# Two-sided channel mix of a 2048 x 2048 map: turned results on all 128 partitions, products of 64 columns in pairs

## The chip, the cores and the metric

One Trainium2 chip, one core of it. The time is the device time of one launch in microseconds, from the first to the last instruction and what lies around it; before the change it is 2727.19 us, the median of 3 runs (2725.29 to 2729.96). Inputs and outputs lie in HBM.

## The reference

The input x is (1, 16, 2048, 2048) in float32. It is normalised over 8 groups of 2 channels, goes through a permutation-equivariant layer, and is added to the result:

```python
def _gn(v, G=8, eps=1e-5):
    ...
    return ((g - m) / jnp.sqrt(s + eps)).reshape(v.shape)
# for each of 15 set partitions of (row in, column in, row out, column out):
#   Yi = einsum(X, weights[i], eye / ones) / denom     (16 x 16 channels)
x = x + _L0_conv_ref(_gn(x), L0_conv_weights, L0_conv_bias)
```

Two of the 15 terms read every element: one takes x[c, i, j] to out[o, i, j], the other takes x[c, j, i] to out[o, i, j], the transposed map. All others are sums over a row, a column, the diagonal or everything; they give a term per output row, one per output column, one for the diagonal and a constant. So the work is: a first pass over x for the sums, and a second pass in which each output element is a 16-channel mix of x at (i, j) and of x at (j, i), with a term per row and a term per column added.

## The kernel before

**First pass** (up to about 650 us). SyncE loads 256 tiles of 128 rows x 2048 columns (1 MB each) into a ring of 8. DVE and ScalarE take row statistics, TensorE adds up the columns (L493: the weights have 32 columns, and four such products stand side by side on output partitions 0, 32, 64 and 96). Then tables are made: `per_row`, `along` (the term per column), `on_diag`, and the mixing matrix `mix`.

**Second pass.** The map is cut into 8 x 8 blocks of 256 x 256. 28 pair blocks p = 0 to 27 handle block (r, s) together with its mirror (s, r); 8 diagonal blocks follow. A block has 8 units (k = 0 to 7) of 8 row steps, or 2048 columns of the working tiles; a partition stands for one channel and one of four row quarters (16 x 4 = 64). For a unit:

- SyncE loads four DMAs of 128 KB from block (r, s) as it lies (`load_rows`, L265) into partitions 0 to 63 of `mixed_in`, in one of 4 slots. Its loop (L314 to L326) waits until unit k is mixed and then loads unit k + 4.
- ScalarE's queue loads the mirror block (s, r) as 16 DMAs of 256 KB, one a channel (`load_strips`, L269), into partitions 64 to 127 of `turned`, which has two buffers; a block's strips are asked for in six bursts (`STRIPS_NEXT`, `STRIPS_LATE`), up to two blocks ahead.
- DVE transposes 64 partitions x 2048 from `turned` into partitions 64 to 127 of `mixed_in` (L637, `turn`, four units ahead: `LEAD`).
- TensorE multiplies all 128 partitions by the 128 x 128 matrix `mix` (L545: four products of 512 columns; a float32 product is two instructions in the trace, so eight) into 4 of the 8 PSUM banks, and adds the term per column by four bf16 products (L551). Partitions 64 to 127 of the result are the direct result for (r, s), 0 to 63 the result for the mirror block, still turned.
- ScalarE moves the four banks to `result` in 8 pieces of 128 x 256 and adds the term per row as bias (L460). It waits first until the store that used the slot has landed (L454).
- DVE transposes partitions 0 to 63 of `result` back (L736, `turn_back`, 64 x 2048) into `turned`. DVE's order is turn_back(k), turn(k + 4), turn_back(k + 1), and so on (`finish_block`, L745).
- GpSimd issues the stores in order: at the start of block p it waits until all of block p - 1 is turned back (L361), then by turns two channels of that block (`store_channels`, L348, 256 KB each) and the four DMAs of one unit of block p (`store_unit`, L344, 128 KB each).

On a diagonal block the turned result is computed too and not used; DVE adds the diagonal term (L721, L729) in place of turn_back, and only the direct result is stored. Strips of block 1 go to the buffer that the first pass's ring and the tables use, so SyncE waits for the tables (L310, L311) before it loads them (L312), and comes to the loop of L314 only then.

A pair block moves 16.78 MB (4.19 MB read twice, written twice), a diagonal block 12.58 MB (no second write).

## Time and profile before

| | us |
|---|---|
| median of the runs | 2727.19 |
| the profiled execution | 2733.36 |
| its span, first to last instruction | 2731.7 |
| first pass and tables | to about 700 |
| pair blocks, 59.3 each | about 700 to 2352 |
| diagonal blocks | 2352 to the end |

Busy times in the rows below are unions of an engine's instructions; the mean of one is longer than its share where instructions overlap (TensorE, ScalarE). "DMA share" counts how long packets were under way against 16 engines, so it can pass 1. PEclk is the granted TensorE clock as a share of 2.4 GHz.

### The profile page before, as it was taken

The numbers are of one execution on the slowest core, as the hardware profiler recorded it, in microseconds if no ns is written. First come the engines' busy times: TensorE is split into PE (matmuls) and PEld (weight loads), VectorE is DVE, ScalarE is ACT, GpSimd is POOL, SyncE is SP. The second block draws the span as 40 slices with busy tenths as digits, with TensorE's granted clock in tenths as the row PEclk, the third lists the DMA queues.
The fourth block names the chain that finished last, engine by engine and source line by source line (L and its number), as shares of the span: only waits on it lengthen the run. The fifth ranks groups of instructions, "written<-read, shape, count | busy, mean of one in ns | idle before, by whom it ended". The sixth has DMA issues, their size and how long they took to land.

```text
span 2731.7 us, 30119 instructions
## 1 busy us (share of the span) xinstructions
PE 1912.7 (70%) x5594; PEld 649.4 (24%) x5594; DVE 2397.0 (88%) x2102; ACT 1292.6 (47%) x2840; POOL 871.9 (32%) x1604
## 2 busy tenths in 40 slices
PE   5666666666576766767666776676767677768777
PEld 0000000001232222222222222222222223223333
DVE  7777777775799999999999999999999999958675
ACT  4666566664243444443444434344444444446455
POOL 0000000000143444444344444444444434534344
PEclk7666666667799899898999889999998998989999
DMA  9999999999699999999999999999999999999996
GB/s 403 421 421 422 421 421 422 422 421 259 135 294 264 294 287 277 304 283 280 275 284 301 255 307 253 310 282 285 289 286 270 286 291 281 277 267 316 257 299 194
DMA packets 451883, 840.86 MB, mean 308 GB/s; under 512 B 58382, under 2 KB 353294, under 8 KB 418958
## 3 DMA queue, kind: packets, MB, share of 16 engines
q1 hardware_dynamic: 211600, 428.21, 46.8%
q0 software_dynamic: 91136, 268.54, 32.0%
q10 hardware_dynamic: 148990, 142.68, 20.8%
q14 instruction: 139, 1.14, 0.1%
q8 instruction: 18, 0.29, 0.0%
HBM read 570.75 MB, written 268.44 MB: 307 GB/s over the span
## 4 chain that ended last, share of the span: by engine, by line
DVE 36%; issue 22%; DMA 22%; ACT 8%; PE 8%; SPq 2%; ACTq 1%; POOL 0%; DVEq 0%; POOLq 0%
DVE turned L736 23%; DMA turned<-in_x 17%; DVE mixed_in L637 12%; ACT mixed_in L409 7%; PE psum L545 6%; DMA mixed_in<-in_x 4%; PE psum L551 1%; SPq L265 1%; SPq L269 1%; DMA out<-result 1%; ACT result L460 1%; ACT mixed_in L404 1%; ACTq L394 0%; ACTq L269 0%; POOL out L348 0%
## 5 line engine op out<-in xcount | busy, mean ns | idle before, releaser
L545 PE MATMUL psum<-mixed_in,mix 128*128 128x512 f32 x2304 | 1222.5, 680 | 561.2 <-DVE mixed_in L637 443.0
L460 ACT ACTIVATE result<-psum,per_row_now 128x256 f32<-128x256 f32 x2304 | 868.0, 490 | 1009.1 <-PE psum L551 554.8
L637 DVE STREAM_TRANSPOSE mixed_in<-turned 64x2048 f32<-64x2048 f32 x288 | 1055.5, 3665 | 53.2 <-DMA turned<-in_x 29.0
L344 POOL DMA_DIRECT2D out<-result x1152 | 610.7, 531 | 1402.6 <-ACT result L460 1085.5
L736 DVE STREAM_TRANSPOSE turned<-result 64x2048 f32<-64x2048 f32 x224 | 827.4, 3694 | 24.5 <-ACT result L460 17.6
L545 PEld LDWEIGHTS psum<-mixed_in,mix 128*128 128x128 f32 x2304 | 477.3, 216 | 1197.3 <-issue 628.3
L493 PE MATMUL psum<-turned,result 128*32 128x512 f32 x2048 | 421.7, 912 | 220.6 <-DMA turned<-in_x 220.6
L348 POOL DMA_DIRECT2D out<-turned x448 | 261.2, 583 | 449.0 <-DVE turned L736 380.7
L592 DVE BATCH_NORM_STATS2 result<-turned 128x6 f32<-128x512 f32 x640 | 394.7, 679 | 0.0
L551 PE MATMUL psum<-along_now,spread 96*128 96x512 bf16 x1152 | 297.0, 379 | 6.9 <-ACT along_now L437 6.9
L404 ACT ACTIVATE mixed_in<-turned 128x2048 bf16<-128x2048 f32 x96 | 183.3, 1910 | 230.5 <-DMA turned<-in_x 230.5
L588 DVE SCALAR_TENSOR_TENSOR result<-turned,result 128x128 f32<-128x128 f32 x256 | 71.9, 281 | 156.5 <-DMA turned<-in_x 156.2
L409 ACT ACTIVATE mixed_in<-turned,result 128x2048 bf16<-128x2048 f32 x96 | 191.1, 1992 | 1.0
L493 PEld LDWEIGHTS psum<-turned,result 128*32 128x32 f32 x2048 | 48.1, 129 | 594.0 <-DMA turned<-in_x 592.1
L551 PEld LDWEIGHTS psum<-along_now,spread 96*128 96x128 bf16 x1152 | 112.0, 97 | 245.2 <-issue 168.5
L436 ACT COPY per_row_now<-per_row 128x64 f32 (+1 forms) x36 | 8.8, 245 | 148.8 <-issue 75.2
L721 DVE TENSOR_TENSOR diag_add<-on_diag,mask 64x32 f32<-64x32 f32 x64 | 10.2, 159 | 55.4 <-ACT result L460 55.2
L598 DVE BATCH_NORM_AGGREGATE result<-result 128x2 f32<-128x24 f32 x160 | 23.8, 215 | 0.0
L588 DVE DVE_READ_ACCUMULATOR result<-turned,result 128x1 f32 x256 | 21.1, 82 | 0.0
L404 ACT ACTIVATION_READ_ACCUMULATOR mixed_in<-turned 128x1 f32 x96 | 17.9, 187 | 0.0
L409 ACT ACTIVATION_READ_ACCUMULATOR mixed_in<-turned,result 128x1 f32 x96 | 17.9, 186 | 0.0
L729 DVE TENSOR_TENSOR result<-result,diag_add 64x32 f32<-64x32 f32 x64 | 13.4, 210 | 2.2
(94 smaller groups left out, 113.8 us busy)
## 6 DMA issues: line engine op xcount, KB each, us to landing
turned<-in_x SPq DMA_DIRECT2D x256, 1024.0 KB, 14.3
mixed_in<-in_x SPq DMA_DIRECT2D x1152, 128.0 KB, 9.6
out<-result POOLq DMA_DIRECT2D x1152, 128.0 KB, 8.4
turned<-in_x ACTq DMA_DIRECT2D x544, 256.0 KB, 10.8
out<-turned POOLq DMA_DIRECT2D x448, 256.0 KB, 9.6
turned<-in_x SPq DMA_DIRECT2D x32, 256.0 KB, 12.0
result<-in_weights ACTq DMA_DIRECT2D x31, 1.0 KB, 5.8
result<-in_consts SPq DMA_DIRECT2D x1, 290.5 KB, 5.2
```

The lines of the kernel that those rows point to most:

```text
L344: pool.dma_start(unit_rows(out, at_block, k, rr), unit_slot(result, UPPER, k, rr)).then_inc(direct_stored[k % SLOTS_IN], 16)
L348: pool.dma_start(channel_dram(out, at_block, c), channel_side(LOWER, par, c)).then_inc(turned_stored[par], 16)
L404: nc.scalar.activation(act_junk[:, n, :], tiles[:, k, :], ACT.Identity, accum_out=act_sums[:, 0, n:n + 1]).then_inc(sums_made, 1)
L409: nc.scalar.activation(act_junk[:, N_ACT + n, :], tiles[:, k, :], ACT.Square, bias=act_means[:, n:n + 1], scale=-1.0, accum_out=act_sums[: ...
L460: one = nc.scalar.activation(result[:, lo:lo + B], banks[:, m, :], ACT.Identity, bias=per_row_now[:, par, k * M_UNIT + m:k * M_UNIT + m + 1])
L493: one = nc.tensor.matmul(psum[32 * j:32 * j + 32, 4, :], const["pick"][:, c:c + 32], tiles[:, g % RING1, j * BANK:(j + 1) * BANK], start=F ...
L545: nc.tensor.matmul(banks[j], mix[:, :], mixed_flat[:, lo:lo + BANK], start=True, stop=False, skip_group_check=True)
L551: one = nc.tensor.matmul(banks[j], spread[0:VP, :], along_now[:, par, :].unsqueeze(1).to_broadcast([VP, units_m, B]), start=False, stop=Tr ...
L588: one = v.scalar_tensor_tensor(dve_junk[:, k, :], tiles[:, k, g * P:(g + 1) * P], 1.0, const["eye"], ALU.mult, ALU.mult, accum_out=ring_di ...
L592: one = v.bn_stats(chunk_stats[:, k, j, :], tiles[:, k, j * BANK:(j + 1) * BANK])
L637: v.transpose(unit_side(mixed_flat, UPPER, k), unit_strips(UPPER, par, k)).then_inc(turned_ready, 1)
L736: return v.transpose(unit_strips(LOWER, par, k), unit_side(result, LOWER, k))
```

## The change

The turned result leaves the shared product. TensorE now makes two kinds of products, each with 64 columns of weights, issued as pairs whose outputs go to partitions 0 to 63 (side 0) and 64 to 127 (side 1) of the same bank. For a unit's turned result, side 0 gets the first 128 columns of the 256, side 1 the other 128: 128 partitions x 1024 in two banks instead of 64 x 2048. For the direct result, side 0 is the even unit and side 1 the odd one, so it comes once for two units (a piece, j = 0 to 3) in banks 4 to 7. Banks 0, 1 hold even units' turned result, 2, 3 odd units'.

ScalarE moves the turned result of even units (8 pieces of 128 x 128) and every direct result (8 pieces of 128 x 256 for two units). DVE moves the turned result of odd units in one `tensor_tensor` of 128 x 1024 from PSUM. `turn_back` is 128 x 1024. Each channel's turned store becomes two DMAs of 128 KB. SyncE waits for `mixed_d`, once a piece, and then loads two units. Even and odd blocks swap which half of the partitions holds the direct input, so `strips_in` needs one buffer where `turned` had two, and no longer shares its place with the ring: the strips of block 1 are asked for without the wait for the tables. Diagonal blocks have no turned product and no turned eviction. Tables are laid out for both halves; a block's terms are copied by three small ScalarE copies, formerly two.

```diff
 # SyncE
             for k in range(SLOTS_IN):
-                for rr in range(Q):
-                    load_rows(sp, first, k, rr)
-            sp.wait_ge(tables_summed, 1)
-            sp.wait_ge(along_ready, 4)
+                load_rows(sp, first, 0, k)
             load_strips(sp, block_of(1, False), 1, range(C))
...
-                for k in range(UNITS - SLOTS_IN if last else UNITS):
-                    sp.wait_ge(mixed, unit_mixed[k])
+                for j in range(PIECES - 2 if last else PIECES):
+                    sp.wait_ge(mixed_d, piece_mixed[j])
+                    for k in (2 * j + SLOTS_IN, 2 * j + 1 + SLOTS_IN):
...
 # GpSimd
                 for c in cs:
-                    pool.dma_start(channel_dram(out, at_block, c), channel_side(LOWER, par, c)).then_inc(turned_stored[par], 16)
+                    for side in range(2):
+                        pool.dma_start(strip_rows(out, at_block, c, side * P, P), strip_out(par, c, side)).then_inc(turned_stored[par], 16)
...
-                    pool.wait_ge(evacuated, p * UNITS + (k + 1 + FREE))
+                    if k % 2 == 0:
+                        pool.wait_ge(evicted_d, p * PIECES + (k // 2 + 2))
                     store_unit(here, k)
...
 # ScalarE
+            def evict_turned(p, par, k):
+                act.wait_ge(mixed_t, p * UNITS + (k + 1))
+                wait_if(act, taken, p * UNITS + (k + 1 - SLOTS_IN))
+                to = t_slot(k).rearrange("p (m s) -> p m s", s=P)
+                for m in range(M_UNIT):
+                    one = nc.scalar.activation(to[:, m, :], t_banks(k)[:, m, :], ACT.Identity,
+                                               bias=row_t_now[:, par, k * M_UNIT + m:k * M_UNIT + m + 1])
+                one.then_inc(evicted_t[k % 2], 1)
+
+            def evict_direct(p, par, j):
+                act.wait_ge(mixed_d, p * PIECES + (j + 1))
+                for slot in (2 * j % SLOTS_IN, (2 * j + 1) % SLOTS_IN):
+                    wait_if(act, direct_stored[slot], p * (2 * UNIT_DMAS) + (j // 2) * UNIT_DMAS)
...
 # TensorE
+            def mix_turned(p, par, k):
+                weights_now = mix[:, H:P] if par else mix[:, 0:H]
...
+                pe.wait_ge(evicted_t[k % 2], p * PIECES + (k // 2 + 1))
+                tiles_now = [(2 * (k % 2) + t, t, side) for t in range(2) for side in range(2)]
+                for bank, t, side in tiles_now:
+                    nc.tensor.matmul(psum[side * H:(side + 1) * H, bank, :], weights_now,
+                                     rows[:, 4 * t:4 * t + 4, side * P:(side + 1) * P],
+                                     start=True, stop=False, skip_group_check=True)
...
+            def mix_direct(p, par, j):
+                weights_now = mix[:, 0:H] if par else mix[:, H:P]
+                pe.wait_ge(evicted_d, p * PIECES + (j + 1))
+                tiles_now = [(4 + t, t, side) for t in range(4) for side in range(2)]
...
+                    if not diag:
+                        mix_turned(p, par, k)
+                    if k % 2 == 1:
+                        mix_direct(p, par, k // 2)
...
 # DVE
                 if k % 2 == 0 and piece_freed:
-                    dve.wait_ge(mixed, p * UNITS + k - 2)
+                    dve.wait_ge(mixed_d, p * PIECES + (k // 2 - 1))
...
+            def evict_turned(p, par, k):
+                dve.wait_ge(mixed_t, p * UNITS + (k + 1))
+                wait_if(dve, taken, p * UNITS + (k + 1 - SLOTS_IN))
+                dve.wait_ge(bias_ready, p * 3 + 3)
+                v.tensor_tensor(t_slot(k).rearrange("p (m s) -> p m s", s=P), t_banks(k),
+                                row_t_now[:, par, k * M_UNIT:(k + 1) * M_UNIT].unsqueeze(2).to_broadcast([P, M_UNIT, P]),
+                                ALU.add).then_inc(evicted_t[k % 2], 1)
+
             def finish_block(p, par, stored):
                 for k in range(UNITS):
+                    if k % 2 == 1:
+                        evict_turned(p, par, k)
                     turn_back(p, par, k, stored).then_inc(taken, 1)
                     ahead(p, par, k, False)
```

## Rows read from the trace of the kernel before

**Rows 1.** The page, part 2: busy tenths in 40 slices of 68 us.

```profile
DVE  7777777775799999999999999999999999958675
DMA  9999999999699999999999999999999999999996
GB/s 403 421 421 422 421 421 422 422 421 259 135 294 264 294 287 277 304 283 280 275 284 301 255 307 253 310 282 285 289 286 270 286 291 281 277 267 316 257 299 194
```

**Rows 2.** Windows: start:end length, busy PE, PEld, DVE, ACT, POOL; clock, DMA share, GB/s.

```profile
672.00:700.00 28.00, 21.13 (x45) 8.27 (x44) 26.62 (x34) 5.71 (x16) 0.00 (x0) 0.74 0.15 29
810.00:2352.00 1542.00, 1089.78 (x2500) 431.37 (x2499) 1528.99 (x417) 638.83 (x1718) 683.74 (x1248) 0.90 1.02 284
1700.30:1759.50 59.20, 41.61 (x97) 16.53 (x96) 58.70 (x17) 23.88 (x65) 26.32 (x48) 0.88 1.05 319
2410.00:2675.00 265.00, 223.44 (x579) 94.57 (x578) 189.66 (x145) 147.69 (x397) 102.40 (x194) 0.95 1.02 283
```

**Rows 3.** Groups by line: operation, shapes, count; busy us, mean ns; idle before.

```profile
L637 DVE STREAM_TRANSPOSE mixed_in<-turned 64x2048 f32<-64x2048 f32 x288 | 1055.5, 3665 | 53.2 <-DMA turned<-in_x 29.0 <-PE psum L551 17.1
L460 ACT ACTIVATE result<-psum,per_row_now 128x256 f32<-128x256 f32 x2304 | 868.0, 490 | 1009.1 <-PE psum L551 554.8 <-issue 375.9 <-DMA out<-result 53.9
L736 DVE STREAM_TRANSPOSE turned<-result 64x2048 f32<-64x2048 f32 x224 | 827.4, 3694 | 24.5 <-ACT result L460 17.6
```

**Rows 4.** Waits in the pair stage (810 to 2352 us): total, times, longest.

```profile
POOL out L348 <- DVE turned L736: 353.3, 26, 14.4
...
PE psum L545 <- DMA mixed_in<-in_x: 22.8, 7, 5.8
```

**Rows 5.** Groups by line: small DVE operations of the tables, and GpSimd's issues.

```profile
L344 POOL DMA_DIRECT2D out<-result x1152 | 610.7, 531 | 1402.6 <-ACT result L460 1085.5 <-DVE result L729 172.1 <-issue 47.5
L348 POOL DMA_DIRECT2D out<-turned x448 | 261.2, 583 | 449.0 <-DVE turned L736 380.7 <-issue 36.1
...
L712 DVE TENSOR_SCALAR on_diag<-psum,small 64x512 f32<-64x512 f32 x1 | 0.8, 756 | 0.0
L711 DVE TENSOR_SCALAR per_row<-psum,small 128x512 f32<-128x512 f32 x1 | 0.8, 751 | 0.0
```

**Rows 6.** Timeline: one tile of L493, then two units of L545 and one L551.

```profile
299.52 1.07 PE L493 MATMUL psum<-turned,result 128*32 128x512 f32 x8 [0.96 <-DMA turned<-in_x]
...
999.60 3.70 PE L545 MATMUL psum<-mixed_in,mix 128*128 128x512 f32 x8 [2.87 <-DVE mixed_in L637]
1003.14 1.03 PE L551 MATMUL psum<-along_now,spread 96*128 96x512 bf16 x4
1006.99 5.40 PE L545 MATMUL psum<-mixed_in,mix 128*128 128x512 f32 x8 [2.83 <-DVE mixed_in L637]
```

**Rows 7.** Chain that ended last, 701 to 743 us: start, length, what.

```profile
701.49 0.46 SPq L269
...
723.05 0.61 SPq L265
...
726.98 10.05 DMA mixed_in<-in_x
737.26 5.90 PE psum L545 x8
```

**Rows 8.** DVE's timeline in the first pair block.

```profile
747.12 3.77 DVE L736 STREAM_TRANSPOSE turned<-result 64x2048 f32<-64x2048 f32 x1 [17.12 <-ACT result L460]
```

**Rows 9.** DMA issues in the pair stage: count, KB each, median us to landing.

```profile
turned<-in_x ACTq DMA_DIRECT2D x419, 256.0 KB, 10.6
mixed_in<-in_x SPq DMA_DIRECT2D x837, 128.0 KB, 9.9
```

**Rows 10.** SyncE's direct loads in the pair stage: ns of one issue, min/median/max.

```profile
L265 SPq DMA_DIRECT2D mixed_in<-in_x x832: 553/562/3430, 813.1 to 2350.4; - x167
```

**Rows 11.** Chain in the diagonal stage: the longest and shortest wait for loads there.

```profile
2475.68 14.57 DMA mixed_in<-in_x
...
2519.30 23.18 DMA mixed_in<-in_x
```

**Rows 12.** Timelines of the end: DVE's last transpose, ScalarE's last eviction.

```profile
2703.94 3.75 DVE L637 STREAM_TRANSPOSE mixed_in<-turned 64x2048 f32<-64x2048 f32 x1
...
2717.21 3.02 ACT L460 ACTIVATE result<-psum,per_row_now 128x256 f32<-128x256 f32 x8 [1.28 <-PE psum L551]
```

More of the change, by code:

```diff
@@ L231, in channel_side, with direct_half @@
[L231 to L237 removed]
+            return t[c, bass.ds(s * B + s0, rows), bass.ds(r * B, B)].rearrange("(b s) r -> s b r", s=32)
+        def direct_half(par):
+            return UPPER if par else LOWER
@@ new lines, in mix_direct @@
+            def mix_direct(p, par, j):
+                weights_now = mix[:, 0:H] if par else mix[:, H:P]
+                pe.wait_ge(evicted_d, p * PIECES + (j + 1))
+                tiles_now = [(4 + t, t, side) for t in range(4) for side in range(2)]
+                for bank, t, side in tiles_now:
+                    lo = unit_cols(2 * j + side) + t * BANK
+                    nc.tensor.matmul(psum[side * H:(side + 1) * H, bank, :], weights_now, mixed_flat[:, lo:lo + BANK],
+                                     start=True, stop=False, skip_group_check=True)
+                if j == 0:
+                    pe.wait_ge(bias_ready, p * 3 + 3)
+                for bank, t, side in tiles_now:
+                    one = nc.tensor.matmul(psum[side * H:(side + 1) * H, bank, :], spread[0:VP, H:P],
+                                           along_now[:, par, :].unsqueeze(1).to_broadcast([VP, 2, B]),
+                                           start=False, stop=True, skip_group_check=True)
+                one.then_inc(mixed_d, 1)
```

267 lines of the change are left out of this document (144 added, 123 removed).

## Prediction, made before the changed kernel had run

> **What bounds the kernel now.** I read the 40 slices first [rows 1]. Two stages show: up to slice 9 the first pass at 421 GB/s, from slice 11 on the second pass at 250 to 316 GB/s, with the DMA engines at 9 tenths in both and DVE at 9 from slice 13 to slice 33. The windows by stage [rows 2] put numbers on the second pass. In the pair stage DVE is busy 1528.99 of 1542 us, 99.2%; TensorE 71%, ScalarE 41%. The DMA share is 1.02 at 284 GB/s. So two resources look full, and the question is which one sets the pace. The groups [rows 3] say what DVE does: per pair block 8 transposes in at 3.665 us and 8 back at 3.694, together 58.9 us of the 59.3 that a block takes (16.78 MB at 283 GB/s). Their idle time over the whole run is 53.2 and 24.5 us, none of it in the steady pair stage. The waits there [rows 4] agree: TensorE waits for loads 22.8 us in 26 blocks, and GpSimd waits for the last turn_back before it may store on (353.3 us in 26 times, 13.6 each). DVE is the bound of the pair stage. The DMA engines are close behind: their packets are under way all the time, and the one stage in which DVE is not full tells what they can do. In the diagonal stage [rows 2] DVE is busy 72%, yet the traffic is 283 GB/s, the same as before, and the share 1.02. A single pair block reached 319 GB/s [rows 2], so 284 is no hard ceiling, but nothing shows it exceeded for long.
>
> **DVE's work.** The transposes in stay. turn_back goes from 64 x 2048 to 128 x 1024 elements. No row shows a transpose on 128 partitions; two table operations of 512 columns took 756 ns on 64 partitions and 751 ns on 128 [rows 5], so DVE's time goes by columns and I take half, 1.85 us (bounds 1.85 and 3.69). The added eviction of an odd unit is 128 x 1024 from PSUM: twice the 751 ns is 1.50, less if part of that is a fixed cost; I take 1.4. Per pair block: 8 x 3.67 + 8 x 1.85 + 4 x 1.4 = 49.8 us, 9.5 less than now. If turn_back did not shorten at all it would be 64.5 us, and the change would lose 5 us a block; the two rows speak against it. In 28 blocks DVE gives up 28 x 9.5 = 266 us. That is the most there is, and it comes only if nothing else is late.
>
> **What is late next.** GpSimd issues 32 unit stores at 0.53 us and now 32 channel stores in place of 16 at 0.58 [rows 5]: 32 x 0.53 + 32 x 0.58 = 35.5 us at most of a block, hidden. ScalarE loses half of the turned evictions and keeps as many pieces of 256 columns for two units as it had for one; it was busy 41% and stays below that plus its queue's issues, hidden. TensorE has the same column work if two products of a pair run side by side, twice the work if not. The trace shows the case for four: the eight instructions of a tile of L493, four products of 32 columns each in two passes, took 1.07 us, while eight instructions of L545 took 3.70 [rows 6]. So products on different output partitions of a bank overlap here, and I take two for the time of one: 8 x (3.70 + 1.03) = 37.8 us a block, hidden under 59. The Trainium skill, "TensorE: Matmul & The Clock Gate", section "Measured speedup vs the span model", gives less than full overlap (three column tiles ran 2.38 times as fast, not 3). By that rule a block would have some 48 us of TensorE work, still below the block's time; the tile in rows 6 shows more overlap than the rule. What is late next is the DMA traffic. Its bytes don't change. At 284 GB/s a block lasts 59.1 us and nothing is gained; at 319, 52.6. Reasons for a little more than 284: GpSimd's wait for the last turn_back [rows 4] shrinks, because DVE comes to it sooner, so stores and loads mix better. Reason against much more: the diagonal stage, which lacks DVE's bound, shows 283. I take 290 GB/s, 57.9 us, 1.4 us less for 27 steady blocks: -38 us. Bounds: 284 (-0) and 319 (-180).
>
> **The start.** Now SyncE waits for the tables and comes to the strips of block 1 at 701.49, and to the loads of unit 4 of block 0 only at 723.05, behind 16 strip DMAs in its own order; they land at 737, TensorE goes on then [rows 7], and DVE stands still 17.12 us until 747.12 [rows 8]. From 672 to 700 us the DMA engines are at 0.15 [rows 2]. After the change the strips of block 1 are asked for in that hole, and SyncE is in its loop when the first piece is mixed. The 17 us go. Next late there would be the unit loads themselves, asked for at about 705 and 10 us on the way, while DVE has four units of work in hand; hidden. The strips (4.19 MB) also leave a busy time for an empty one, which is part of how 290 GB/s could come. -17 us, bounds -10 and -25. The extra table products and copies lie beside DVE's first transposes; at most +2 us, taken as 0.
>
> **The loads by pieces.** SyncE's wait is now for a piece. The loads of units k + 4 and k + 5 go out after both k and k + 1 are mixed, eight DMAs in a burst. The lead for an even unit falls from nearly four unit times (about 25 us) to about one piece time (14.8). A load takes 9.9 us to land in the median [rows 9] and its issue 0.56 us [rows 10], so the eighth is there 4.5 + 9.9 = 14.4 us after the wait ends. That is just covered in the median, not in the worst cases: the chain in the diagonal stage holds waits of 14.57 to 23.18 us for such loads [rows 11]. I charge nothing in the pair stage and nothing in the diagonal stage, where TensorE's halved product (no turned result) works the other way; bounds over both -15 and +60.
>
> **The end.** The last transpose in ends at 2707.69 and the last eviction at 2720.23 [rows 11, 12]: the last units are TensorE's at 4.3 us each. With halved products the last piece costs 4.7 + 3.0 behind the last transpose, 7.7 instead of 12.5 us; the stores of two units then go out together, 2 us more. -3 us (bounds -10, +2).
>
> **The sum.** -38 - 17 - 3 = -58 us. The profiled execution, 2733.4, would become 2675; it lies 6.2 above the median, so the median 2727.2 becomes 2669.
>
> **The rivals.**
> (A) As above: DVE leaves the bound, DMA takes it at about 290 GB/s. 2669.
> (B) The traffic flows better than any long stage shows now, near 319 GB/s: 52.6 us a block, -180 - 17 - 3 = -200, 2527. For it: the block at 319 [rows 2], the stores that no longer stop at each block's start. Against: the diagonal stage.
> (C) The traffic stays at 284 in the pair stage: only the start and the end are gained, 2707; with the burst loads costing some 20 us in the diagonal blocks it is 2727, no change.
> (D) Slower: the loop of the piece loads takes DVE's place. Loads wait for mixed_d; they land; TensorE does two turned units and a direct piece; that frees the slots. Two pieces need at least 4.5 us of issue, the landing L, and 2.4 + 4.7 us of products [rows 6, 10]. It decides where (4.5 + L + 7.1) / 2 passes 14.8 us, at L = 18. A second loop runs through TensorE: DVE's eviction of an odd unit (1.4), the next odd unit's turned product and the direct one (7.1, and 1.7 more where the clock is low, as the unit of 5.40 us beside 3.70 shows [rows 6]), then DVE's transpose (3.7) that waits for that piece: 13.9 us of 14.8, close as well. With L at 19 on the whole: 15.3 us a piece, +2 us a block, +54; in the diagonal stage +4 us a block, +32; with the start and the end +66, 2793.
> (E) The pairs don't run side by side: TensorE needs 2 x 37.8 = 75.7 us a block, 16.4 more than now, 28 times +459, less the start, 3169. Only a difference between pairs of 64 and quads of 32 columns could bring it.
>
> **How the numbers follow.** (A) 0.42, (B) 0.18, (C) 0.15, (D) 0.20, (E) 0.05. Predicted: 2669. What this kernel's measurement can tell from no change is about 0.2%, 5.5 us. Faster: A, B and 0.12 of C, 0.72. Same: 0.03 of C and 0.04 of D, 0.07. Slower: the rest of D and E, 0.21. Range: from 2530 to 2770; below it lies a third of B, above it a third of D, and E, together about 0.18. It is wide because the forecast's main term is a DMA rate that the trace bounds only by 284 and 319.
>
> **What the next profile would show.** DVE's busy share in the pair blocks near 85%, with waits for TensorE or for loads; L736's successor near 1.85 us; the DVE eviction near 1.4. For A the windows of the pair stage at about 290 GB/s and a share of 1.0. For B over 305. The DVE gap of 17 us before the fifth unit gone. For D DMA shares below 0.95 in the pair stage with TensorE or DVE waiting for mixed_in's loads or each other. For E products of a pair that start one after the other, and TensorE at 9 tenths. The forecast is wrong if the rate is set by more than the bytes, such as by how the strips' loads share the engines with the stores, or if the loops of D bind.

## The result, and the profile of the changed kernel

The change made the kernel slower: 3014.68 us, median of 4 runs (2997.05 to 3022.31), against 2728.57 for the kernel before in 4 runs (2725.29 to 2730.51), ratio 1.104 with a 95% interval of 1.099 to 1.110. The profiled execution took 3020.7 us, its span 3019.0. Predicted was 2669, range 2530 to 2770.

The page of the changed kernel, part 1 (busy us, share, instructions) and part 2 (40 slices of 75 us), beside [rows 1]:

```profile
PE 1925.8 (64%) x8306; PEld 591.4 (20%) x8306; DVE 2128.8 (71%) x2221; ACT 1105.4 (37%) x2620; POOL 1111.9 (37%) x2052
...
DVE  7777777759768777777777776777876775554545
ACT  5666666653323332333323332333333331212212
POOL 0000000002445545555554555555554556222223
PEclk6676666668878787888877877888888887767767
DMA  9999999997999999999999999999999999999996
GB/s 405 422 421 421 421 421 422 421 302 169 264 225 265 263 240 244 271 269 251 247 263 234 254 242 273 252 264 269 254 285 246 249 265 268 204 209 201 189 180 171
```

DVE is down from 9 tenths to 7 and 8, as meant. The DMA slices still read 9, but the traffic fell to 225 to 285 GB/s, and to 171 to 209 in the last seven slices, the diagonal blocks. Windows of the changed kernel (same columns as [rows 2]): most of the pair stage, then most of the diagonal stage.

```profile
810.00:2500.00 1690.00, 1167.52 (x4932) 426.21 (x4930) 1262.84 (x515) 546.11 (x1722) 897.83 (x1648) 0.81 0.98 257
2640.00:2960.00 320.00, 125.02 (x464) 39.01 (x466) 154.75 (x118) 63.17 (x174) 82.60 (x156) 0.70 0.94 194
```

257 GB/s where there were 284, and 194 where there were 283 [rows 2]. DVE is busy 75% and 48%, no engine is full, and the DMA share fell only from 1.02 to 0.98 and 0.94: packets were under way nearly all the time, with fewer bytes moved. The packets are hardly smaller: from 1000 to 2200 us it was 340.61 MB in 239161 packets before and 308.59 MB in 220815 after, 1.42 and 1.40 KB each. The DMA issues on the page say the same (count, KB each, median us to landing), beside [rows 9]; these are over the whole run:

```profile
mixed_in<-in_x SPq DMA_DIRECT2D x1152, 128.0 KB, 12.2
...
strips_in<-in_x ACTq DMA_DIRECT2D x544, 256.0 KB, 12.8
```

On the page of before the two medians were 9.6 and 10.8 us. The groups by line answer to [rows 3] and [rows 5]:

```profile
L706 DVE STREAM_TRANSPOSE mixed_in<-strips_in 64x2048 f32<-64x2048 f32 x288 | 1057.7, 3673 | 263.0 <-PE psum L605 259.9
L583 PE MATMUL psum<-mixed_in,mix 128*64 128x512 f32 x1792 | 635.1, 843 | 555.6 <-DMA mixed_in<-in_x 408.0 <-DVE result L820 135.0 <-DVE mixed_in L706 12.3
L600 PE MATMUL psum<-mixed_in,mix 128*64 128x512 f32 x2304 | 612.6, 677 | 281.4 <-DMA mixed_in<-in_x 248.6 <-ACT result L480 28.9 <-DVE mixed_in L706 3.9
L368 POOL DMA_DIRECT2D out<-strips_out x896 | 496.9, 555 | 173.4 <-issue 72.6 <-DVE strips_out L807 29.3
L807 DVE STREAM_TRANSPOSE strips_out<-result 128x1024 f32<-128x1024 f32 x224 | 434.0, 1938 | 188.6 <-DMA out<-strips_out 178.5 <-ACT result L469 4.9
L820 DVE TENSOR_TENSOR result<-psum,row_t_now 128x1024 f32<-128x1024 f32 x112 | 134.7, 1202 | 1.8
```

TensorE (L583 the turned products, L600 the direct ones) now stands idle 408.0 + 248.6 us for direct loads. DVE (L706 the transpose in, L807 back, L820 its eviction) waits 259.9 us for TensorE and 178.5 us for the stores that used `strips_out`. Waits between 1000 and 2200 us (total, times, longest), to be set beside [rows 4], give the order:

```profile
PE psum L583 <- DMA mixed_in<-in_x: 278.3, 81, 8.4
DVE mixed_in L706 <- PE psum L605: 166.1, 56, 9.5
DVE strips_out L807 <- DMA out<-strips_out: 121.5, 18, 11.7
PE psum L583 <- DVE result L820: 79.0, 26, 4.1
```

TensorE waited 22.8 us for these loads in the whole pair stage before [rows 4]; now 278.3 in 1200 us. Two readings of the timeline are needed later. The first is a turned product of TensorE, the second DVE's wait for stores at the start of a block:

```profile
1521.76 1.90 PE L583 MATMUL psum<-mixed_in,mix 128*64 128x512 f32 x8
```

```profile
1554.32 1.95 DVE L807 STREAM_TRANSPOSE strips_out<-result 128x1024 f32<-128x1024 f32 x1 [8.82 <-DMA out<-strips_out]
```

Eight instructions of the turned product, four products, ran in 1.90 us; unpaired, eight took 3.70 [rows 6]. That is the shortest: where TensorE had waited before it, the same eight took up to 3.68 us, and the mean by the groups is 635.1 / 224 = 2.8 us, against 1222.5 / 288 = 4.2 for a unit of L545 before.

The chain that ended last, from 1527 to 1563 us in the pair stage, shows what holds a block (start, length, what):

```profile
1527.91 18.86 DMA mixed_in<-in_x
1547.00 3.68 PE psum L583 x8
1551.53 3.72 PE psum L600 x16
1555.26 0.88 PE psum L605 x8
1562.12 15.02 DMA mixed_in<-in_x
```

A direct load lands, TensorE does a turned unit and a direct piece, SyncE issues the eight loads that waited for the piece (6.28 us), and the last of them is waited for again. The next loads on this chain start at 1594.35, 1627.86, 1663.18 and 1693.01 us and last 16.82, 17.96, 14.37 and 18.97 us: five rounds in 165.1 us, 33.0 each. The loads that go out after piece j are for piece j + 2, so a round serves two pieces, and a block of four pieces takes 66 us; measured were 65.7.

Where the 286 us went: the first transpose of the first diagonal block starts at 2353 us before and 2502 after, +149 over the start and the pair blocks; from there to the end it is 379 us before and 517 after, +138. Eight diagonal blocks lose nearly as much as 28 pair blocks. Block times in the table below are differences between starts of blocks' first transposes in DVE's timeline: pair blocks from block 2 to 27, diagonal blocks from 29 to 34. Each kernel stands beside a run of the kernel before on the same chip, since that one gave 2733 to 2751 us in the four groups of runs. All but the changed kernel and b_start ran once. The runs of one kernel lie up to 28 us apart (b_start, 2735.84 to 2763.59), so a difference under about 25 us in a single run says little, and b_mirror and b_start, which lost nothing, show diagonal blocks of 46.4 and 46.0 us.

| kernel | us | over before | pair block | diagonal block | direct load / strip, us to landing |
|---|---|---|---|---|---|
| before | | | 59.3 | 44.4 | 9.6 / 10.8 |
| changed | 3014.7 | +286 | 65.7 | 64.7 | 12.2 / 12.8 |
| a_unit | 2834.4 | +102 | 60.2 | 56.6 | 10.7 / 15.6 |
| b_piece | 2797.7 | +65 | 59.9 | 49.5 | 10.5 / 11.6 |
| b_swap | 2848.3 | +116 | 61.7 | 51.0 | 13.2 / 15.0 |
| a_alt | 3035.3 | +303 | 65.7 | 64.8 | 12.1 / 12.8 |
| a_order | 3101.7 | +357 | 68.3 | 65.3 | 13.2 / 14.1 |
| a_unit_ord | 2900.5 | +156 | 62.5 | 57.4 | 13.0 / 16.2 |
| b_both | 2999.3 | +255 | 63.7 | 63.6 | 12.8 / 15.9 |
| b_stpc | 2769.0 | +24 | 59.3 | 49.2 | 9.5 / 11.0 |
| a_cross | 2876.4 | +125 | 62.1 | 55.6 | 9.6 / 10.3 |
| a_unit_cross | 2790.5 | +39 | 59.7 | 50.8 | 8.1 / 10.6 |
| b_mirror | 2748.5 | -3 | 59.6 | 46.4 | 10.1 / 11.2 |
| b_cross | 2860.2 | +109 | 62.0 | 55.1 | 13.4 / 16.1 |
| b_later | 2868.0 | +122 | 61.3 | 55.2 | 9.5 / 11.1 |
| b_start | 2746.5 | 0 | 59.6 | 46.0 | 10.5 / 11.7 |

### The profile page after: what moved, and what is told of

It reads as the page before. It is cut to its first block, busy times and chain, and to the rows that moved or that the text cites. A ratio compares the mean times of both kernels' runs of the same rounds, so it can differ in the third digit from the quotient of the medians.

```text
span 3019.0 us, 36729 instructions
## 1 busy us (share of the span) xinstructions
PE 1925.8 (64%) x8306; PEld 591.4 (20%) x8306; DVE 2128.8 (71%) x2221; ACT 1105.4 (37%) x2620; POOL 1111.9 (37%) x2052
## 4 chain that ended last, share of the span: by engine, by line
DMA 50%; PE 21%; SPq 12%; ACT 7%; issue 6%; DVE 2%; ACTq 1%; POOL 0%; POOLq 0%; DVEq 0%
DMA mixed_in<-in_x 38%; SPq L287 12%; DMA strips_out<-in_x 12%; PE psum L600 10%; PE psum L583 7%; ACT mixed_in L430 6%; PE psum L605 2%; PE psum L589 1%; DVE mixed_in L706 1%; ACT mixed_in L425 0%; DVE result L820 0%; ACTq L415 0%; ACT result L480 0%; ACTq L411 0%; ACT result L427 0%
## 5 line engine op out<-in xcount | busy, mean ns | idle before, releaser
L706 DVE STREAM_TRANSPOSE mixed_in<-strips_in 64x2048 f32<-64x2048 f32 x288 | 1057.7, 3673 | 263.0 <-PE psum L605 259.9
L583 PE MATMUL psum<-mixed_in,mix 128*64 128x512 f32 x1792 | 635.1, 843 | 555.6 <-DMA mixed_in<-in_x 408.0
L480 ACT ACTIVATE result<-psum,row_d_now 128x256 f32<-128x256 f32 x1152 | 436.3, 490 | 1275.4 <-PE psum L605 1247.7
L600 PE MATMUL psum<-mixed_in,mix 128*64 128x512 f32 x2304 | 612.6, 677 | 281.4 <-DMA mixed_in<-in_x 248.6
L807 DVE STREAM_TRANSPOSE strips_out<-result 128x1024 f32<-128x1024 f32 x224 | 434.0, 1938 | 188.6 <-DMA out<-strips_out 178.5
L529 PE MATMUL psum<-strips_out,result 128*32 128x512 f32 x2048 | 424.0, 917 | 217.0 <-DMA strips_out<-in_x 217.0
L368 POOL DMA_DIRECT2D out<-strips_out x896 | 496.9, 555 | 173.4 <-issue 72.6
L659 DVE BATCH_NORM_STATS2 result<-strips_out 128x6 f32<-128x512 f32 x640 | 394.8, 680 | 0.0
L600 PEld LDWEIGHTS psum<-mixed_in,mix 128*64 128x64 f32 x2304 | 214.1, 163 | 623.4 <-issue 558.1
L583 PEld LDWEIGHTS psum<-mixed_in,mix 128*64 128x64 f32 x1792 | 158.2, 172 | 836.8 <-issue 794.9
L469 ACT ACTIVATE result<-psum,row_t_now 128x128 f32<-128x128 f32 x896 | 246.8, 417 | 189.6 <-PE psum L589 132.6
L589 PE MATMUL psum<-along_now,spread 96*64 96x512 bf16 x896 | 184.8, 488 | 6.2 <-ACT along_now L459 6.2
L605 PE MATMUL psum<-along_now,spread 96*64 96x512 bf16 x1152 | 151.2, 378 | 0.0
L820 DVE TENSOR_TENSOR result<-psum,row_t_now 128x1024 f32<-128x1024 f32 x112 | 134.7, 1202 | 1.8
## 6 DMA issues: line engine op xcount, KB each, us to landing
mixed_in<-in_x SPq DMA_DIRECT2D x1152, 128.0 KB, 12.2
strips_in<-in_x ACTq DMA_DIRECT2D x544, 256.0 KB, 12.8
```

The source lines that it names most:

```text
L368: pool.dma_start(strip_rows(out, at_block, c, side * P, P), strip_out(par, c, side)).then_inc(turned_stored[par], 16)
L480: one = nc.scalar.activation(result[:, lo:lo + B], banks[:, m, :], ACT.Identity, bias=row_d_now[:, par, j * M_UNIT + m:j * M_UNIT + m + 1])
L529: one = nc.tensor.matmul(psum[32 * j:32 * j + 32, 4, :], const["pick"][:, c:c + 32], tiles[:, g % RING1, j * BANK:(j + 1) * BANK], start=F ...
L583: nc.tensor.matmul(psum[side * H:(side + 1) * H, bank, :], weights_now, rows[:, 4 * t:4 * t + 4, side * P:(side + 1) * P], start=True, sto ...
L589: one = nc.tensor.matmul(psum[side * H:(side + 1) * H, bank, :], spread[0:VP, 0:H], along_now[:, par, side * P:(side + 1) * P].unsqueeze(1 ...
L600: nc.tensor.matmul(psum[side * H:(side + 1) * H, bank, :], weights_now, mixed_flat[:, lo:lo + BANK], start=True, stop=False, skip_group_ch ...
```

## The experiments

Names that begin with a_ start from the changed kernel, with b_ from the one before. Theory 1: SyncE's loads go out by pieces of two units, so they come late. Theory 2: the change sends direct loads and strips to the same half of the partitions at the same time. In the kernel before the direct loads always go to partitions 0 to 63 and the strips to 64 to 127. In the changed one the halves swap with each block; the direct loads under way are those of block p + 1 while the strips under way are those of block p + 2, and with this swap both sit in one half. Theory 3: the loop of DVE's eviction, TensorE and DVE's transpose.

**a_unit: the direct product and the loads once a unit again.**

```diff
-                tiles_now = [(4 + t, t, side) for t in range(4) for side in range(2)]
+                tiles_now = [(4 + t, t, k % 2) for t in range(4)]
...
-                    if k % 2 == 1:
-                        mix_direct(p, par, k // 2)
+                    mix_direct(p, par, k)
...
+                    sp.wait_ge(mixed_d, unit_mixed[k])
```

> The changed kernel with the direct product made once a unit, unpaired (four products of 64 columns on side k % 2), so that SyncE loads one unit after each unit again, as before the change. Everything else of the change stays. Theory 1 (loads by pieces: the lead falls and eight DMAs go out at once): the lead of four units is back, pair blocks return from 65.8 to 58 or 59 us, diagonal blocks from 65 to about 44, the whole to 2700. Theory 2 (the change sends direct loads and strips to the same half of the partitions, where DMA packets take longer): pair blocks stay at 62 or more and diagonal blocks above 58, the whole at 2900 or more. Theory 3 (the loop DVE's eviction, TensorE, DVE's transpose): TensorE's work per unit rises from 3.6 to 6.5 us, so it would get worse, over 3050.

Measured 2834.4, between what theories 1 and 2 gave. Theory 3 is out as the main cause, since TensorE got more to do and the kernel 180 us faster (its busy time in 1200 us rose from 830 to 1053, and its clock from 0.81 to 0.98). With the lead back, the pair blocks came down from 65.7 to 60.2. The diagonal blocks came back only from 64.7 to 56.6, so theory 1 alone is not enough; the strips even took longer to land, 15.6 us.

**b_piece: loads by pieces in the kernel before.**

```diff
-                    sp.wait_ge(mixed, unit_mixed[k])
+                    if k % 2 == 0:
+                        sp.wait_ge(mixed, unit_mixed[k + 1])
```

> The kernel before with SyncE's loads by pieces: it waits at even k until unit k + 1 is mixed and then loads units k + 4 and k + 5. One part of the change alone. Theory 1: pair blocks 63 to 66 us, diagonal blocks 55 to 65, the whole 2950 to 3000. Theory 2: next to nothing in the pair blocks (59.3 to 60), a few us in the diagonal blocks, the whole at most 2760. Theory 3: no change.

Measured 2797.7, +65. Neither expectation for the whole held: in the pair blocks it cost next to nothing (59.9), in the diagonal ones 3 to 5 us each. TensorE's wait for loads between 1000 and 2200 us went from 17.3 to 241.1 us, and most of it was absorbed, since DVE still had the longest work there (1174.83 of 1200 us).

**b_swap: the halves mirrored in odd blocks in the kernel before.**

```diff
-            eng.dma_start(unit_slot(mixed_flat, LOWER, k, rr), ...
+            eng.dma_start(unit_slot(mixed_flat, UPPER if par else LOWER, k, rr), ...
...
-                eng.dma_start(channel_side(UPPER, par, c), ...
+                eng.dma_start(channel_side(LOWER if par else UPPER, par, c), ...
```

> The kernel before with the two halves of the partitions mirrored in odd blocks, as the change does it: direct loads to partitions 64 to 127 and strips to 0 to 63 there, the stores and transposes mirrored too. The matrix is symmetric under this, but the terms per row, per column and on the diagonal are not mirrored, so these terms are wrong in odd blocks; no work is left out. Since strips are loaded one to two blocks ahead, most strips now land in the half into which the direct loads go at that time, where before they always went to different halves. Theory 2: packets of loads take longer (L265 and L269 to landing 12 to 13 us in place of 9.6 and 10.8), pair blocks 63 us or more, diagonal blocks 55 or more, the whole over 2900. Theories 1 and 3: 2728, no change.

Measured 2848.3, +116, with the loads' landing at 13.2 and 15.0 us. No engine's work, no byte and no wait of the program differs from the kernel before; only the partitions do. The loss is smaller than expected (over 2900; blocks of 61.7 and 51.0). The edit mirrors the stores too, so in the pair stage the direct stores of a block and the turned stores of the block before it also leave from one half, which they don't in the changed kernel; a_cross below moves the loads alone.

**a_alt: two blocks' strips by turns to the two halves.**

```diff
-            load_strips(sp, first, 0, range(C))
+            for c in range(C):
+                load_strips(sp, first, 0, [c])
+                load_strips(sp, block_of(1, False), 1, [c])
...
-            load_strips(sp, block_of(1, False), 1, range(C))
```

> The changed kernel with the strips of blocks 0 and 1 (8.4 MB, one to partitions 64 to 127, the other to 0 to 63) asked for by turns, channel by channel, at the end of the first pass. This measures the disputed rate by itself: in the changed kernel the strips of one block alone, all to one half, come in at about 190 GB/s with the DMA engines full. Theory 2: by turns to both halves the rate is over 300 GB/s in that stretch. Theory 1: it stays near 190. The whole changes by less than 20 us either way.

Windows from 650 to 670 us, of the changed kernel and then of a_alt:

```profile
650.00:670.00 20.00, 10.77 (x54) 6.23 (x47) 5.99 (x26) 10.44 (x17) 0.00 (x0) 0.76 1.14 202
```

```profile
650.00:670.00 20.00, 10.76 (x51) 6.86 (x48) 5.99 (x26) 9.69 (x17) 0.00 (x0) 0.67 1.13 241
```

With the DMA engines full in both, one half takes 202 GB/s and two halves by turns 241: the direction of theory 2, far from the size expected (over 300). So two halves are better, and by turns in one queue is not the full remedy. In the kernel before the same stretch, also into one half, has 196 GB/s.

**a_order: GpSimd's channel stores ahead of its wait.** A fourth theory came from DVE's wait for `strips_out`: 121.5 us in 18 blocks is 6.7 us each, about what a pair block lost. Channels 14 and 15 of block p - 1 stand behind GpSimd's wait for the last piece of block p.

```diff
-                    if not first:
-                        store_channels(behind, 1 - par, range(2 * k, 2 * k + 2))
+                    if not first and k % 2 == 0:
+                        store_channels(behind, 1 - par, range(2 * k, 2 * k + 4))
```

> The changed kernel with one thing moved in GpSimd's order: the four channels of a piece (8 DMAs) are stored ahead of the wait for the piece's direct eviction, so channels 14 and 15 of block p - 1 no longer stand behind the wait for the last piece of block p. Theory 4 (that order makes DVE wait at each block's start for the stores that used its buffer, 121.5 us in 18 blocks, 6.7 each): the wait goes and up to 6 us a pair block, pair blocks 60 to 62, diagonal blocks unchanged at 65, the whole 2860 to 2920. Theories 1 and 2 (loads by pieces, one half): the wait goes, but the block is then held by the loads, pair blocks 64 to 65.5, the whole 2980 or more.

Measured 3101.7, slower still, with pair blocks of 68.3 us, more than any theory gave. DVE's waits in a_order, 1000 to 2200 us:

```profile
DVE mixed_in L706 <- PE psum L605: 271.8, 68, 11.3
DVE strips_out L807 <- DMA out<-strips_out: 58.1, 17, 8.1
```

The wait halved, as theory 4 has it, and DVE's other wait grew by 105.7 us. The direct loads land in 13.2 us instead of 12.2, probably because eight stores in a row hold them up. The wait for stores was not what held the block, so theory 4 falls as the main cause.

**a_unit_ord: the same order on a_unit.** The edits of a_unit and of a_order together.

> a_unit (direct product and loads once a unit) and the moved channel stores of a_order together. In a_unit DVE waited 121.3 us in 20 blocks for those stores. Theory 4: pair blocks 60.2 to 55 or 57 us, the whole 2720 to 2770 with diagonal blocks still at 57. Theory 2 alone (the half's rate holds the block): 59.5 to 60.2, the whole 2815 or more.

Measured 2900.5, again slower than without the reorder. The whole fits theory 2's "2815 or more", but 62.5 us a pair block is outside what either theory gave. From 1000 to 2200 us DVE's wait for those stores fell from 121.3 to 6.6 us, while its waits for strips and for TensorE rose from 47.7 + 45.1 to 115.0 + 117.6. Its direct loads land in 13.0 us where a_unit has 10.7.

**b_both: loads by pieces and mirrored halves together in the kernel before.** The edits of b_piece and of b_swap.

> The kernel before with both parts that cost something alone: loads by pieces (b_piece, +65 us) and mirrored halves in odd blocks (b_swap, +116 us; its terms per row and on the diagonal are wrong in odd blocks, no work is left out). If they only add: 2913, pair blocks 62.3, diagonal blocks 56. If the short lead hurts more where packets are slower (theories 1 and 2 together explain the changed kernel): 2950 to 3020, pair blocks 64 to 66, diagonal blocks 60 to 65. Under theory 4 the pair blocks stay at 62.3.

Measured 2999.3, +255, where the two parts alone cost 65 + 116 = 181. Diagonal blocks 63.6 us against 64.7 in the changed kernel, pair blocks 63.7 against 65.7, windows of 1000 to 2200 us and 2450 to 2700:

```profile
1000.00:2200.00 1200.00, 815.77 (x1824) 327.72 (x1822) 1092.17 (x304) 468.31 (x1254) 501.69 (x912) 0.86 1.01 265
2450.00:2700.00 250.00, 170.17 (x372) 68.34 (x370) 138.68 (x87) 92.17 (x246) 77.89 (x145) 0.83 1.01 219
```

Two edits, neither of which touches how the turned result is made, make the kernel before nearly as slow as the changed one, and together they cost more than their sum, as expected if slower packets make a short lead shorter. TensorE's wait for direct loads from 1000 to 2200 us is 368.4 us here, 241.1 in b_piece and 254.7 in b_swap.

**b_stpc: GpSimd's stores by pieces in the kernel before.**

```diff
 # diagonal blocks
-                    pool.wait_ge(taken, p * UNITS + (k + 1 + FREE))
+                    if k % 2 == 0:
+                        pool.wait_ge(taken, p * UNITS + (k + 2 + FREE))
...
 # pair blocks
-                    pool.wait_ge(evacuated, p * UNITS + (k + 1 + FREE))
+                    if k % 2 == 0:
+                        pool.wait_ge(evacuated, p * UNITS + (k + 2 + FREE))
```

> The kernel before with GpSimd's stores by pieces: at even k it waits for unit k + 1 and then stores both units, the channels in their old places. Theory 4: DVE's turn_back waits for the channel stores at each block's start, some 2 to 5 us a block, pair blocks 61 to 64, the whole 2780 to 2860. Without theory 4: 2728 to 2745.

Measured 2769.0, +24, between the two expectations and no more than the runs scatter. The pair blocks didn't move (59.3), and DVE's wait for stores didn't arise, so this run doesn't tell what that wait costs in the changed kernel. The diagonal blocks took 49.2 us, against 44.4 before and 46.0 and 46.4 in b_start and b_mirror. Stores by pieces may be a smaller, third part of the loss there, of 3 to 5 us a block; one run doesn't settle it.

**a_cross: the strips in the other half, DVE takes them across.** The repair that theory 2 asks for, in two lines:

```diff
-            lo = turned_half(par) + 32 * (c // C8)
+            lo = direct_half(par) + 32 * (c // C8)
...
-                half = turned_half(par)
-                v.transpose(unit_side(half, k), ...
+                half = direct_half(par)
+                v.transpose(unit_side(turned_half(par), k), ...
```

> The changed kernel with only the place of the strips swapped: the strips of an even block lie in partitions 0 to 63 of strips_in, those of an odd block in 64 to 127, and DVE's transpose takes them across to the other half. The strips under way (of block p + 2) and the direct loads under way (of block p + 1) then go to different halves, as before the change. Nothing else moves. Theory 2 as the missing factor beside the loads by pieces: what remains is b_piece's loss and the waits for stores, pair blocks 61 to 63 us, diagonal blocks 50 to 52, the whole 2760 to 2850. Without theory 2: 3014, no change. If a transpose across halves costs DVE more, L706 over 3.67 us.

Measured 2876.4, +125 instead of +286: more than half of the loss is gone, though the whole and the diagonal blocks lie above the ranges given. Here only the place of the strips moves and no store does, so the cost is one of loads into one half. Strips land in 10.3 us (12.8), direct loads in 9.6 (12.2). Its pair and diagonal blocks, 62.1 and 55.6, stand above b_piece's. From 1000 to 2200 us TensorE still waits 195.6 us for direct loads, and its wait for DVE's eviction (L820) is 155.6 us where the changed kernel has 79.0: the loop of theory 3 probably takes a part once loads come sooner. DVE's transpose across the halves costs what it did:

```profile
L706 DVE STREAM_TRANSPOSE mixed_in<-strips_in 64x2048 f32<-64x2048 f32 x288 | 1056.2, 3668 | 165.2 <-PE psum L605 159.0
```

**a_unit_cross: both repairs.** The edits of a_unit and of a_cross.

> Both repairs on the changed kernel: direct products and loads once a unit (a_unit) and strips and direct loads to different halves (a_cross). Theories 1 and 2 together: diagonal blocks back to 45 to 50 us, pair blocks 57 to 59, the start 20 us shorter than in the kernel before, the whole 2660 to 2760. If theory 2 is wrong: 2834, as a_unit.

Measured 2790.5, +39, somewhat above the range. The pair blocks are at 59.7, the diagonal ones at 50.8, near b_stpc's 49.2; the stores still go out by pieces here. Waits in a_unit_cross, 1000 to 2200 us:

```profile
DVE strips_out L807 <- DMA out<-strips_out: 107.2, 20, 8.4
PE psum L601 <- ACT result L479: 102.4, 76, 6.2
```

The loads are nearly off the list (TensorE waits 16.1 us for direct loads, DVE 17.3 for strips). What is left is DVE's wait for stores at each block's start and TensorE's wait for ScalarE's eviction of the single set of banks 4 to 7. TensorE, whose direct products are unpaired again, is busy 1058.35 of these 1200 us, more than DVE's 995.54, and the traffic is 281 GB/s at a DMA share of 0.98. Which of these holds the block at 59.7 wasn't tested.

**b_mirror and b_cross: the control, and the opposite.** In b_mirror the halves are swapped in all blocks, in b_cross the strips always go to partitions 0 to 63, to the direct loads.

```diff
 # b_mirror
-            eng.dma_start(unit_slot(mixed_flat, LOWER, k, rr), ...
+            eng.dma_start(unit_slot(mixed_flat, UPPER, k, rr), ...
-                eng.dma_start(channel_side(UPPER, par, c), ...
+                eng.dma_start(channel_side(LOWER, par, c), ...
...
 # b_cross
-                eng.dma_start(channel_side(UPPER, par, c), ...
+                eng.dma_start(channel_side(LOWER, par, c), ...
...
-                    pool.dma_start(channel_dram(out, at_block, c), channel_side(LOWER, par, c)) ...
+                    pool.dma_start(channel_dram(out, at_block, c), channel_side(UPPER, par, c)) ...
...
-                v.transpose(unit_side(mixed_flat, UPPER, k), unit_strips(UPPER, par, k))
+                v.transpose(unit_side(mixed_flat, UPPER, k), unit_strips(LOWER, par, k))
```

> Control for b_swap: the kernel before with the halves mirrored in all blocks, not only in odd ones (direct loads always to 64 to 127, strips to 0 to 63; the terms per row and on the diagonal are wrong, no work is left out). Loads then always go to different halves. Theory 2 (same half at the same time): 2728 to 2740. If b_swap was slow because these partitions are slower for these loads: 2850 or more.

> The opposite of the control: the kernel before with the strips always in partitions 0 to 63 of turned, where the direct loads go too; DVE takes them across to 64 to 127, and writes the turned result across to 64 to 127 of turned. All loads now go to one half, all the time. Theory 2: at least b_swap's loss, pair blocks 62 to 66 us, diagonal blocks 52 to 60, the whole 2850 to 3000. Without it: 2728.

b_mirror 2748.5, nothing lost; b_cross 2860.2, +109, with landings of 13.4 and 16.1 us. Which half serves which load is free; that both go to one half costs. Windows of b_mirror and then of b_cross:

```profile
1000.00:2200.00 1200.00, 846.36 (x1941) 335.28 (x1940) 1189.91 (x325) 498.17 (x1338) 530.93 (x966) 0.90 1.02 283
2450.00:2700.00 250.00, 208.50 (x535) 88.23 (x536) 181.45 (x133) 137.76 (x370) 92.09 (x173) 0.94 1.00 274
```

```profile
1000.00:2200.00 1200.00, 822.55 (x1860) 331.67 (x1860) 1086.79 (x311) 476.81 (x1278) 508.40 (x924) 0.86 1.05 271
2450.00:2700.00 250.00, 184.69 (x433) 75.39 (x432) 143.97 (x106) 111.59 (x299) 76.30 (x144) 0.87 1.04 237
```

At the same DMA share, or a higher one, 274 GB/s falls to 237 in the diagonal stage. In b_cross the turned stores leave from 64 to 127 too, so in the pair stage it isn't a change of the loads alone; in the diagonal stage, which has no turned stores, it is.

**b_later: a shorter lead without a burst.**

```diff
-                unit_mixed = [p * UNITS + (k + 1) for k in range(UNITS)]
+                unit_mixed = [p * UNITS + (k + 2) for k in range(UNITS)]
```

> The kernel before with each unit's loads waiting one unit longer (after unit k + 1 is mixed, unit k + 4 is loaded), one unit at a time: three units of lead, no burst. If b_piece's loss (pair blocks +0.6 us, diagonal blocks +5, the whole +65) comes from the lead: at least the same here, +60 to +120. If it comes from the burst of eight DMAs: under +20.

Measured 2868.0, +122, with loads that land as fast as ever (9.5 us). So a shorter lead is enough to explain b_piece, without the eight DMAs at once: one unit less for every unit costs more than b_piece, where only every second unit lost one. The kernel before had no lead to give away.

**b_start: the gain at the start alone.**

```diff
-            sp.wait_ge(tables_summed, 1)
-            sp.wait_ge(along_ready, 4)
-            load_strips(sp, block_of(1, False), 1, range(C))
...
+                    if first and k < 4:
+                        if k == 0:
+                            act.wait_ge(tables_summed, 1)
+                            act.wait_ge(along_ready, 4)
+                        load_strips(act, following, 1 - par, range(4 * k, 4 * k + 4))
```

> The kernel before with the strips of block 1 taken out of SyncE's order: ScalarE's queue asks for them, four after each of the first four evictions of block 0 (it waits for the tables once), and SyncE is in its loop of direct loads at once. The prediction's step on the start alone: DVE's gap of 17 us ahead of the fifth unit goes, in part or whole, if ScalarE's evictions are not held up by the issues; 8 to 17 us faster, ratio 0.994 to 0.997, nothing else changes. Against it: ScalarE's issues stall behind full queues and the gap only moves, ratio 1.000.

Ratio 0.9998, interval 0.9974 to 1.0021, from 12 runs and 17 of the kernel before: nothing. The gap only moved, as DVE's and ScalarE's timelines of b_start show:

```profile
748.10 3.62 DVE L639 STREAM_TRANSPOSE mixed_in<-turned 64x2048 f32<-64x2048 f32 x1 [10.22 <-DMA turned<-in_x]
```

```profile
706.89 11.01 ACTq L269 DMA_DIRECT2D turned<-in_x  x1
```

DVE now waits for the strips themselves, which land no sooner, and one issue on ScalarE's queue stood for 11 us. The DMA engines were as empty from 672 to 700 us as before:

```profile
672.00:700.00 28.00, 20.77 (x45) 8.09 (x44) 26.67 (x32) 5.33 (x13) 0.35 (x1) 0.82 0.17 35
```

So SyncE's order alone gains nothing. The changed kernel fills this stretch, since its strips have a place of their own, at one half's rate:

```profile
672.00:700.00 28.00, 21.78 (x81) 9.69 (x81) 27.22 (x33) 5.12 (x17) 0.00 (x0) 0.83 1.00 170
```

That this is what helped it is the reading that is left; it wasn't tested by itself. No version that beats the kernel before was found, and none moved more than the 284 GB/s of the kernel before from 1000 to 2200 us, so whether 290 was within reach stays open.

## Why the prediction was wrong, step by step

- **What bounds the kernel now**: nothing speaks against it. b_piece left TensorE waiting for loads 241.1 us in 1200 and hardly moved the pair blocks, as it should if DVE set their pace. How close the DMA side was behind depended on where the loads went, which the prediction didn't ask.
- **DVE's work**: held. turn_back took 1.94 us (1.85 predicted), the eviction 1.20 (1.4), and 8 x 3.67 + 8 x 1.94 + 4 x 1.20 = 49.7 us a block, 49.8 predicted. It was worth nothing, because the loop of the loads came in above 59.3.
- **TensorE in pairs**: the overlap held. Eight instructions in 1.90 us are half of 3.70; rival (E) is out. The sum was short, since products that follow a wait are longer: 830.27 us in 1200 are 45.5 us a block, 37.8 predicted. GpSimd's issues, 32 x 0.53 + 32 x 0.56 = 35 us a block, stayed hidden.
- **What is late next, the DMA rate at 290 GB/s (-38 us)**: this step failed. It came to 257 in the pair stage and 194 in the diagonal one, and pair blocks took 65.7 us, not 57.9. I took the rate as a property of the bytes and bounded it from below by 284, the value of the kernel before, though the change also moved where loads go. The text names "how the strips' loads share the engines with the stores" as what would make it wrong, but the partitions of the loads weren't looked at. In the kernel before one half for both streams costs 116 and 109 us (b_swap, b_cross, in which stores share a half too; nothing in b_mirror), and taking it out of the changed kernel gives back 161 of the 286 (a_cross). The sign was in the trace of before: the strips of block 0, all into one half at the end of the first pass, came at 196 GB/s with a DMA share of 1.13.
- **The loads by pieces, charged at nothing**: this step failed too. "Just covered in the median" was taken as covered, but a piece needs the last of eight loads. Their issues took 6.28 us (from 1556.40 us), not 4.5, and the loads on the chain last 14.37 to 18.97 us in the pair stage, where the median landing is 12.2. b_piece shows +65 alone, in the diagonal stage for the most part, and b_later +122. With slower packets beside it, the two cost 255 together. The bound of +60 was short, as it took the landing times of the trace as given.
- **The diagonal stage at 0**: failed with these two. It was thought to gain from TensorE's halved product; its chain is of loads, up to 23.08 us long, as in [rows 11], but ten times from 2637.59 to 2948.68 us. Their starts lie 32.6 us apart, the round of the pair stage again, two to a block of 64.7. Three of them (chain of the changed kernel, 2640 to 2960 us):

```profile
2826.21 21.52 DMA mixed_in<-in_x
2860.72 23.08 DMA mixed_in<-in_x
2897.75 22.28 DMA mixed_in<-in_x
```

- **The start, -17 us**: held in the changed kernel. Block 1's first transpose starts at 730.3 us instead of 750.9, -20.6. The reason was only half right: b_start took SyncE's order away and gained nothing, so by what is left the empty DMA stretch counted.
- **The end, -3**: from the last transpose's end at 2992.97 to the last eviction's at 3004.94 it was 12.0 us, 7.7 predicted, about as long as before (12.5), so this step missed; the eviction ahead of the last one waited 7.1 us for a store.
- **The rivals**: (D) named the loop that did bind, TensorE's wait for direct loads behind a wait by pieces, and gave 2793 at a landing of 19 us. Its terms were 4.5 of issue, the landing, and 7.1 of products; a round measured 33.0 us, with 6.3 of issue, loads of 14.4 to 19.0, and products of 9.1 (1547.00 to 1556.14 us). The prediction doubted such landings; what made the loads late, the halves, it didn't have. Its second loop, through DVE's eviction, was not the main cause (a_unit), though TensorE's wait for that eviction is 155.6 us in 1200 in a_cross.

Not settled: the 31 us between b_both (+255) and the changed kernel (+286), little more than the scatter, and the rest in a_unit_cross. The waits for stores and for ScalarE's eviction stand there beside TensorE's longer work, and b_stpc shows 24 us for stores by pieces in one run, but they weren't taken away one by one.

## What to carry to other kernels

When an engine is relieved, ask first what the layout that relieves it does to the transfers: into which partitions each stream goes while the other is under way, and how many units ahead of its use a load is asked for. Here, with a DMA share of 1 and loads that land in 10 us, a coarser release cost 65 us alone; try such a coarser wait by itself in the old kernel before the layout is built. A bound for a rate must come from a stretch with the new pattern, not from the average of the old one.

## What the runs showed of the hardware

Two streams of loads into one half of the partitions cost 109 and 116 us of 2740 (b_cross, b_swap, whose stores also share a half) where the same streams into different halves cost nothing (b_mirror), and parting them gave back 161 us in the changed kernel (a_cross). Packets stay under way longer, so the DMA share reads full at 237 GB/s (b_cross, diagonal stage, 1.04) as at 274 (b_mirror, 1.00). The Trainium skill, "SBUF — State Buffer", section "Door 1: The DMA port swizzle (why `[64,N]` ≈ `[32,N]`)", says that partitions 0 to 63 are reached by one set of 8 of the 16 DMA ports and 64 to 127 by the other, with 196 GB/s measured for one half. The trace agrees, with 196 and 202 GB/s for strips into one half (before and changed kernel, 650 to 670 us). The Trainium skill, "SBUF — State Buffer", section "Can I just issue two DMAs to hit both halves?", gives only 6% for two transfers at once to two halves. This case differs, and the measurement decides: by turns to two halves gave 19% (202 to 241 GB/s in a_alt), and over a whole kernel it was 4% (b_mirror against b_cross).

DVE's transpose of 64 x 2048 took 3.67 us whether it stayed in its half or crossed to the other (a_cross). In a_unit the direct products run unpaired, yet TensorE's busy time a pair block rose only from 45.5 to 52.8 us (830 and 1053 us in 1200), while its granted clock rose from 0.81 to 0.98: busier, it ran at a higher clock, which paid for part of the added work.
